# Four graph layers over one adjacency matrix: another layout for four parked row blocks, and another place for two groups of weight loads

**Profile.** One profiled execution on the slowest core, in us unless ns is written; L12 is line 12 of the kernel. 1 busy time (PEld: TensorE's weight loads), 2 busy tenths in 40 slices (PEclk: granted clock), 3 DMA queues, 4 the chain that ended last, 5 costly groups with the idle time before them and its releaser, 6 DMA issues. The chain is left out here.

```text
span 896.4 us, 13949 instructions
## 1 busy us (share of the span) xinstructions
PE 859.8 (96%) x5260; PEld 534.5 (60%) x5260; DVE 586.1 (65%) x1566; ACT 465.1 (52%) x631; POOL 124.5 (14%) x275
## 2 busy tenths in 40 slices
PE   1989999999999999999999999999999999999996
PEld 1878888985445455545545554587455555575565
DVE  5677878779884766766776787676534334465434
ACT  2657556656896958958777788653100000000122
POOL 1001101102000130232122012121200000010222
PEclk9999999999999999999999999999999999999998
DMA  9999676411010010100100000000000000000111
GB/s 318 306 275 425 267 261 249 115 14 30 13 13 1 1 13 1 13 1 0 13 1 1 7 1 0 4 2 1 0 1 1 1 1 1 1 2 1 34 56 65
DMA packets 23693, 56.13 MB, mean 63 GB/s; under 512 B 8269, under 2 KB 17099, under 8 KB 21067
## 3 DMA queue, kind: packets, MB, share of 16 engines
q1 hardware_dynamic: 23626, 55.24, 19.1%
HBM read 51.81 MB, written 3.42 MB: 62 GB/s over the span
## 5 line engine op out<-in xcount | busy, mean ns | idle before, releaser
L921 PE MATMUL sum<-zone,xs 128*128 128x512 f16 (+1 forms) x1092 | 232.0, 364 | 0.5 <-DVE zt L1165 0.5
L814 PE MATMUL sum<-adj_t,xs 128*128 128x256 fp8e4 (+1 forms) x1688 | 228.0, 292 | 0.7 <-DVE adj_t L1226 0.7
L814 PEld LDWEIGHTS sum<-adj_t,xs 128*128 128x128 f16 x1688 | 164.4, 98 | 48.6 <-issue 1.0
L921 PEld LDWEIGHTS sum<-zone,xs 128*128 128x128 f16 x1092 | 106.8, 98 | 113.0 <-DVE zt L1165 1.0
L1392 DVE TENSOR_TENSOR zone<-zone 128x1024 f16<-128x1024 f32 (+1 forms) x91 | 104.3, 1146 | 96.7 <-ACT zone L545 96.7
L904 PE MATMUL sum<-adj_t,xs 128*128 128x512 fp8e4 (+1 forms) x728 | 158.9, 364 | 0.0
L545 ACT ACTIVATE zone<-zone 128x1024 f16<-128x1024 f32 (+1 forms) x91 | 90.1, 990 | 92.6 <-PE sum L921 83.9
L1382 DVE SCALAR_TENSOR_TENSOR zone<-zone,columns,adj_t 128x512 f32<-128x512 f32 (+1 forms) x182 | 120.8, 705 | 0.8 <-issue 0.7
L904 PEld LDWEIGHTS sum<-adj_t,xs 128*128 128x128 f16 x728 | 71.2, 98 | 73.9 <-ACT zt L622 0.2
L481 ACT ACTIVATE zone<-slb,columns 128x512 f32<-128x512 f32 (+1 forms) x182 | 114.5, 677 | 0.3
L386 POOL TENSOR_TENSOR little<-little 128x2 f32<-128x2 f32 x52 | 15.9, 306 | 615.9 <-DVE little L1238 364.6
(11 more groups left out here) (190 smaller groups left out, 859.2 us busy)
## 6 DMA issues: line engine op xcount, KB each, us to landing
zone<-in_adj_dram SPq DMA_DIRECT2D x19, 1663.5 KB, 8.2
adj_t<-in_adj_dram SPq DMA_DIRECT2D x4, 1600.0 KB, 8.7
out_dram<-x SPq DMA_DIRECT2D x6, 512.0 KB, 2.9
x<-in_x_dram SPq DMA_DIRECT2D x2, 1280.0 KB, 7.8
zone<-in_adj_dram SPq DMA_DIRECT2D x2, 832.0 KB, 8.6
zone<-in_adj_dram SPq DMA_DIRECT2D x2, 831.5 KB, 11.9
slb<-sl_rows SPq DMA_DIRECT2D x6, 256.0 KB, 4.7
zone<-in_adj_dram SPq DMA_DIRECT2D x1, 1455.6 KB, 8.1
```

The costliest lines, as they stand in the source:

```text
L814: ins = mm(bank[:, f, 0:width], parts[:, 2 * q + mi, part, f * P:(f + 1) * P], adj_t[:, 2 * q + mi, start:start + width], start=(is_first ...
L921: ins = mm(PA[:, f, 0:width], xs[:, 2 * q + mi, part, f * P:(f + 1) * P], wr[:, g % WRS, wpart, mi, 0:width], start=(q == 0 and mi == 0 an ...
```

**Starting point.**

- time, median of 3 runs (lowest to highest): 898.8 us (898.46 to 899.26)
- profiled execution: its own time, its span: 898.43 us, 896.4 us
- TensorE: matmul busy, weight loads busy: 859.8 us (96%), 534.5 us
- VectorE, ScalarE, GpSimd busy: 586.1, 465.1, 124.5 us
- granted TensorE clock, mean over the span: 0.997
- read from HBM: 51.81 MB

**Task.**

```python
def L0(x, adj, W, b):                      # 8 heads of 32
    H_ = einsum('nd,hde->hne', x, W)
    return einsum('nm,hme->hne', adj, H_) + b        # heads side by side
def L1(x, adj, ...):
    attn_a = sigmoid(cat([adj @ x, x]) @ Wa.T + ba)  # attn_b likewise with Wb, bb
    h = x @ W_sa
    scores = (h @ a_sa[:256])[:, None] + (h @ a_sa[256:])[None, :]
    e = where(adj != 0, exp(-leaky_relu(scores, 0.01)), 0)
    x_a = e / (e.sum(1, keepdims=True) + 1e-5) @ h
    return sigmoid(attn_a * x_a + attn_b * (adj @ (x @ W_gcnb) + b_gcnb))
def L2(x, adj, W, b):
    return (adj != 0) @ (x @ W + b) / (adj != 0).sum(0)[:, None]
def L3(x, adj, W1, b1, W2, b2):
    A = adj + eye(N); r = A.sum(1) ** -0.5
    return (r[:, None] * A * r[None, :]) @ ((x @ W1.T + b1) @ W2.T + b2)
x = layernorm(x + L0(x)); x = layernorm(x + L1(x))
x = layernorm(x + L2(x)); x = layernorm(x + L3(x))
```

**Modification.** Row blocks 4 to 7 are parked in the same bytes of `adj_t` (bytes 1024 to 3071 of each partition's 26 lines). Before, each block took a 512 byte column of all 26 lines; now it takes the full 2048 bytes of six lines and one 1 KB half of a seventh, so that its loads have runs of 2 KB and its cast is two instructions, one of six lines and one of the half. The loads of `wsa`, `a_sa`, `w31` and `w32` move from behind block 5 to behind block 8, those of `wg`, `ba`, `bb`, `wa`, `wb` from behind block 7 to behind block 10. One wait of VectorE for `late_loaded` is removed; a memset follows the new layout.

```diff
--- before.py
+++ after.py
@@ -149,7 +149,10 @@
         t_w32 = ut[:, 1, D:2 * D].rearrange("p (k h) -> p k h", k=2)
         bytes_row = [adj_b[:, i * Q:(i + 1) * Q, NP - NARROW:NP] for i in range(2)]
         adj_f = adj_t[:, :, :].bitcast(F32)
-        spare = [adj_f[:, :, (DIRECT + i) * P:(DIRECT + i + 1) * P] for i in range(4)]
+        SPAN = slice(DIRECT * P, NP // 4 - NARROW // 4)
+        half_span = [slice(SPAN.start, SPAN.start + NARROW), slice(SPAN.start + NARROW, SPAN.stop)]
+        spare = [(adj_f[:, 6 + 13 * j + i:12 + 13 * j + i, SPAN] if i else adj_f[:, 13 * j:13 * j + 6, SPAN],
+                  adj_f[:, 6 + 13 * j:7 + 13 * j, half_span[i]]) for j in range(2) for i in range(2)]
         words_row = [adj_w[:, i * Q:(i + 1) * Q, (NP - NARROW) // 4:NP // 4] for i in range(2)]
         pack_w, pack_b = spill[:, :].bitcast(I32), spill[:, :].bitcast(U8)
         two_bits, four_bits = pack_w[:, 0:384], pack_w[:, 384:576]
@@ -266,11 +269,10 @@
 
                 slot = (k + 2) % 4
                 if 4 <= k < 8:
-                    home, arrived = spare[k - 4], spare_loaded[k - 4]
-                    last = N - (NB - 1) * P
-                    sp.dma_start(home[:, 0:NB - 1, :], adj[k * P:(k + 1) * P, 0:N - last].rearrange("p (b m) -> p b m", b=NB - 1)
-                                 ).then_inc(arrived, 16)
-                    sp.dma_start(home[:, NB - 1, 0:last], adj[k * P:(k + 1) * P, N - last:N]).then_inc(arrived, 16)
+                    (most, rest), arrived = spare[k - 4], spare_loaded[k - 4]
+                    six = 6 * 2 * NARROW
+                    sp.dma_start(most, adj[k * P:(k + 1) * P, 0:six].rearrange("p (b m) -> p b m", b=6)).then_inc(arrived, 16)
+                    sp.dma_start(rest[:, 0, 0:N - six], adj[k * P:(k + 1) * P, six:N]).then_inc(arrived, 16)
                     return
                 if 8 <= k < 12:
                     sp.wait_ge(quad_done, Q * (k // 2 - 3))
@@ -291,13 +293,13 @@
                 sp.dma_start(w02[:, k, 0:D].rearrange("p (h e) -> p h e", h=HEADS),
                               w0[:, k * P:(k + 1) * P, :].rearrange("h p e -> p h e")).then_inc(w0_loaded, 16)
             sp.dma_start(bias02[:, :], b0.rearrange("h e -> (h e)").partition_broadcast(P)).then_inc(w0_loaded, 16)
-            for k in range(2, 6):
+            for k in range(2, 9):
                 row_block(k)
             sp.dma_start(wsa[:, :, 0:D], w_sa.rearrange("(k p) o -> p k o", p=P)).then_inc(w_loaded, 16)
             sp.dma_start(t_asa, a_sa[0, :].partition_broadcast(P)).then_inc(w_loaded, 16)
             sp.dma_start(t_w31, w31).then_inc(w_loaded, 16)
             sp.dma_start(t_w32, w32.rearrange("(k p) h -> p k h", p=P)).then_inc(w_loaded, 16)
-            for k in range(6, 8):
+            for k in range(9, 11):
                 row_block(k)
             sp.dma_start(wg[:, :, 0:D], w_gcn.rearrange("(k p) o -> p k o", p=P)).then_inc(late_loaded, 16)
             sp.dma_start(bab[:, 0:1], ba.partition_broadcast(P)).then_inc(late_loaded, 16)
@@ -305,7 +307,7 @@
             for k in range(2):
                 sp.dma_start(wg[:, k, D:D + 1], wa[0, k * P:(k + 1) * P].rearrange("(p o) -> p o", o=1)).then_inc(late_loaded, 16)
                 sp.dma_start(wg[:, k, D + 1:D + 2], wb[0, k * P:(k + 1) * P].rearrange("(p o) -> p o", o=1)).then_inc(late_loaded, 16)
-            for k in range(8, NB):
+            for k in range(11, NB):
                 row_block(k)
 
             def left_row(c):
@@ -356,7 +358,7 @@
             g.memset(x32[:, NB - 1, :], 0.0).then_inc(const_made, 1)
             g.memset(idf[:, :], 0.0).then_inc(const_made, 1)
             g.memset(pad[:, :], 0.0).then_inc(const_made, 1)
-            g.memset(adj_f[:, NB - 1, (DIRECT + 1) * P - 1:(DIRECT + 4) * P:P], 0.0).then_inc(const_made, 1)
+            g.memset(adj_f[:, 6:20:13, SPAN.start + NARROW - 1:SPAN.stop:NARROW], 0.0).then_inc(const_made, 1)
             pool.wait_ge(const_made, 5)
             g.affine_select(out=idf[:, :], in_=idf[:, :], compare_op=ALU.not_equal, fill=1.0, base=0,
                             pattern=[[-1, P]], channel_multiplier=1).then_inc(const_made, 1)
@@ -505,8 +507,10 @@
                 if k >= 2 * DIRECT + 2:
                     act.wait_ge(packed, k - 2 * DIRECT - 1)
                 if k < 8:
-                    a.activation(bytes_row[k % 2].rearrange("p c (h n) -> p c h n", h=2),
-                                 spare[k - 4].rearrange("p (c h) n -> p c h n", h=2), ACT.Copy).then_inc(cast_done, 1)
+                    most, rest = spare[k - 4]
+                    a.activation(bytes_row[k % 2][:, 0:Q - 1, :].rearrange("p (b h) n -> p b h n", h=2),
+                                 most.rearrange("p b (h n) -> p b h n", h=2), ACT.Copy)
+                    a.activation(bytes_row[k % 2][:, Q - 1:Q, :], rest, ACT.Copy).then_inc(cast_done, 1)
                 else:
                     a.activation(bytes_row[k % 2], raw[:, slot, :].rearrange("p (c n) -> p c n", c=Q),
                                  ACT.Copy).then_inc(cast_done, 1)
@@ -1124,7 +1128,6 @@
                                            op0=ALU.mult, op1=ALU.add).then_inc(w1_centered, 1)
 
             def weights_end():
-                dve.wait_ge(late_loaded, 16 * 7)
                 prep(v.scalar_tensor_tensor(out=junk[0], in0=vrow[:, 1, :], scalar=1.0, in1=vrow[:, 1, :],
                                             op0=ALU.mult, op1=ALU.mult, accum_out=kcol[:, 0:1]))
                 assert made[0] == 25
```

**Forecast.** TensorE sets the end, interrupted early by late adjacency codes. Its waits of 2.19, 1.19 and 0.16 us go, sum 3.54 us, while 0.98 us stay, giving 895.3 us, range 893.8 to 897.3.

**After the run.** Change in run time: -0.23%.

The changed kernel takes 896.23 us (median of 11 runs, 895.94 to 897.93), the kernel before 898.46 us in the same comparison; the ratio is 0.9977 with a 95% interval of 0.9969 to 0.9984, so it is faster by 1.4 to 2.8 us. Runs of one kernel spread by about 2 us, and the slowest of the changed kernel (897.93 us) has a mean granted clock of 0.995 where its others have 0.997 or 0.998; between the fastest runs the gain is 1.79 us (895.94 against 897.73). The profiled execution took 895.94 us, with a span of 893.9 us; that of the kernel before took 898.43 us.

The account below looks back on a forecast made before the run.

Parts of the forecast that it names:

- The third stop: TensorE's 1.19 us idle ahead of the third transposes of adjacency codes in the first layer; forecast to go entirely.
- The first stop: TensorE's 0.16 us idle ahead of the first transposes of adjacency codes in the first layer; forecast to go.
- The second stop: TensorE's 2.19 us idle ahead of the second transposes of adjacency codes, reached at about 64 us; forecast to go entirely.
- The fourth stop: TensorE's 0.98 us idle ahead of the fourth transposes of codes; forecast to stay, VectorE preparing second-layer weights before that packing.
- The rival forecast: VectorE paces 85 to 106 us, TensorE waits 3.5 us at 106.62, added casts cost 0.9: 899.7 us; slower 0.03.
- The added casts: ScalarE's extra small cast per parked row block; estimated at some 0.3 us on top of 2.98 us each.
- Nothing given back later: Behind the removed waits nothing has slack to take back the 3.54 us; TensorE stays fed to the layer's end.

**Why the prediction was right in direction and cause, and too large in size.**

The forecast was 895.3 us, a gain of 3.5 us over 898.8; measured were 896.23 us, a gain of 2.2 us (1.4 to 2.8). Direction and cause hold: the gain is TensorE's waiting time ahead of the transposes of codes in the first layer, which fell by 2.14 us, from 4.52 to 2.38, because row blocks 4 to 9 of the adjacency matrix come earlier. Block 7, forecast to be there by about 52 us, had landed by 53.0 us, against 61.0 before the change. With the 2 KB runs alone, the weights left where they were, the kernel took 896.0 us, the whole gain; with the weight loads moved alone it took 896.88 us (the kernel before took 898.08 us in that comparison). Either part brings block 7 in time, so their gains do not add.

**The third stop, right.** It was forecast that the 1.19 us ahead of the third transposes would go, because blocks 8 and 9 are there when ScalarE comes to cast them. The trace after shows no wait for a load ahead of either cast and no stop at the third transposes (75.24 us).

**The first stop, right, but too small to judge.** It was forecast that the 0.16 us ahead of the first transposes of codes would go, and they are gone in the trace after. They were gone as well with the weight loads moved alone, where block 5 was cast no sooner and TensorE merely came 0.4 us later, so this term is no larger than what differs from run to run.

**The second stop, wrong in size.** This is the step that failed: the stop ahead of the second transposes was forecast to fall by its whole 2.19 us, and fell by 0.79. The chain from the load to the transposes was drawn as load, cast, code; the packing on VectorE stands between cast and code, and was taken as ready whenever the cast was. VectorE takes its work in order, and ahead of packing block 6 stand the variances of the first row blocks, a wait of 1.69 us for GpSimd and the scaling of the rows. Block 6 was cast by 56.93 us and packed from 61.39 us on, and block 7 was coded at 64.66 us, not at the forecast 62.5. The bound could have been read before the change: ahead of packing block 7 VectorE was idle for only 0.70 us, so an earlier cast could bring that packing forward by those 0.70 us and little more, whatever the load saved (the other 0.09 us of the 0.79 are that VectorE now runs the two packings back to back). With the packing of blocks 6 and 7 put ahead of the variances, the loads and casts of the changed kernel unaltered, the remaining 1.40 us vanished, a new wait of 0.38 us for the unpacking appeared, and the kernel took 895.17 us. The same reordering on the kernel before, where the loads are late, left the stop at 2.30 us and took 899.05 us, 0.97 us more than that kernel: there the load was the pacer, and VectorE only 0.70 us behind it.

**The fourth stop, right.** The stop ahead of the fourth transposes was forecast to stay at 0.98 us, because VectorE prepares weights of the second layer ahead of that packing, and it did stay. The rival forecast, that VectorE paces this stretch already and would swallow the whole gain there, is refuted: TensorE comes 2.74 us earlier to the fourth transposes (103.88 against 106.62) and waits there no longer than before.

**The added casts, smaller than estimated.** The small second cast was put at 0.3 us a block. From the start of block 6's cast to the start of block 7's the trace shows 2.97 us (53.86 to 56.83), against 2.88 for a cast in one part and what follows it (47.35 to 50.23 before): 0.09 us. (The rival forecast put all four at 0.9 us; four times 0.3 are 1.2, and four times 0.09 less than 0.4.) The Trainium skill, "ScalarE: Activation LUTs", section "What ACT_TABLE_LOAD costs", gives an ACTIVATE with immediate scale and bias a fixed 186 ns, of which back-to-back ones overlap by about 93, so that one more would cost about 93 ns, an estimate; the 0.09 us of the trace agree.

**Nothing given back later, nearly so.** In the two profiled executions the lead is 2.74 us at the fourth transposes and 2.49 us at the end. It shrinks by 0.25 us: 0.09 of it at a wait for VectorE near 207 us (0.49 us before, 0.58 after), the rest in steps too small to be traced to a cause. Of the 2.74 us, 0.34 came before the stops and look like chance: block 3 was there earlier in the profiled run after, which differs from run to run (TensorE went on at 35.35 to 36.24 us in five profiles, and did not stop at all in a sixth).

**What to carry to other kernels.**

When a wait is traced to a load, follow every engine between the load and the stalled one, in each engine's own order, and read how long each had been idle when the late thing came: the smallest of these idle times, here VectorE's 0.70 us and not TensorE's 2.19, bounds what an earlier load can bring, to 0.1 us here (it brought 0.79). Two remedies of the same lateness do not add; either of them uncovers the next pacer. And where such a pacer is the order of an engine's work, moving one piece forward pays only if what it displaces is not needed soon: here 0.38 us of 1.40 came back as another wait, and with the loads still late the move cost time.

**What the runs showed of the hardware.**

Runs of 512 bytes to each partition were clearly slower than runs of 2 KB, with the DMA engines full in both: from 41 to 49 us, while the parked blocks came in, 296 GB/s (busy share 1.05) with the old layout and the weight loads moved, against 384 GB/s (1.05) with the whole change. Whole rows of 13 KB came at 428 GB/s (1.01) from 70 to 77 us of the kernel before. The Trainium skill, "DMA: Bandwidth & Descriptors", section "Specifications", puts the smallest transfer for line rate at 512 B; here the measurement decides, and 512 bytes were not enough. The same section puts the HBM limit of a core at about 358 GB/s; with one core running, the traces show more, the 384 and 428 GB/s above.

The profiled execution of the kernel with the new layout alone took 898.17 us where the median of its runs was 896.0. Its trace shows TensorE standing still for 2.28 us until 36.19 us, and then a granted clock of 0.62 in the 4 us that follow:

```profile
33.00:36.00 3.00, 0.92 (x9) 0.58 (x6) 1.53 (x7) 0.00 (x0) 0.28 (x1) 1.00 1.01 394
36.00:40.00 4.00, 3.81 (x27) 3.05 (x28) 0.45 (x1) 1.80 (x3) 0.00 (x0) 0.62 1.06 385
```

That stretch has 27 matmuls, against 47 in the changed kernel's, where the stop was 1.40 us long and the clock stayed at 1.00. So between the two levels of 1.2 and 2.4 GHz TensorE spent most of these 4 us at the lower one: eight matmuls of a step took 1.91 us there (from 38.00 us) and 1.04 us in the changed kernel. By the fourth step behind the stop TensorE was 2.50 us later than in the changed kernel (41.36 against 38.86 us): 0.84 us are the later end of the stop (36.19 against 35.35), the other 1.66 the lower clock. The run ended 2.2 us above the median, as much as the whole change brings. That the longer stop lowered the clock is what these rows suggest; it was not tried by itself, and its length alone cannot be the reason, as stops of 2.19 and 2.30 us near 66 us, before the change and with the packing moved there, left the clock at 1.00.
